# Clearing stores moved behind the twelfth group of gathers, first statistics ahead of the epsilon operations, and a dummy first root

## The edit

The fourteen clearing stores move from ahead of the third group of gathers to ahead of the group with index 12, and read a small zero tile of their own instead of the zeros that lie in a load buffer; the load into that buffer no longer waits for them. VectorE converts the indices and takes the statistics of block 0 first, and then does the epsilon operations, which have a semaphore of their own. ScalarE runs one root into an unused tile during setup.

```diff
+        no_rows = sb("no_rows", [P, D])
+        root_first = sb("root_first", [P, 1])
...
-            N_PARAMS = 2 * J + 1
+            N_PARAMS = 2 * J
...
             def scalar_setup(act):
-                act.dma_start(epst, epsilon...).then_inc(params, 16)
+                act.dma_start(epst, epsilon...).then_inc(eps_in, 16)
...
                 act.wait_ge(const, 4)
+                act.activation(root_first[:, :], lneps[:, 0:1], ACT.Sqrt)
...
             def clear_slots(pool):
+                pool.wait_ge(zeroed, 3)
                 for j in range(WT):
-                    pool.dma_start(table[N + j * P:N + (j + 1) * P, :], zeros[:, 0:D]).then_inc(s_sent[j], 16)
+                    pool.dma_start(table[N + j * P:N + (j + 1) * P, :], no_rows[:, :]).then_inc(s_sent[j], 16)
...
             def vector_setup(dve):
...
+                dve.memset(no_rows[:, :], 0.0).then_inc(zeroed, 1)
...
-                dve.wait_ge(params, 16 * N_PARAMS)
+                dve.wait_ge(indices, 16)
+                dve.wait_ge(dst_indices, 16)
+                for k, i in ((src_k, src_i), (dst_k, dst_i)):
+                    dve.tensor_copy(flat(k), flat(i)).then_inc(turned, 1)
+
+            def vector_gain(dve):
+                dve.wait_ge(eps_in, 16)
                 dve.tensor_scalar(eps1[:, 0:1], epst, 1.0, None, ALU.add).then_inc(sized, 1)
...
                 dve.wait_ge(sized, 6)
-                dve.wait_ge(indices, 16)
-                dve.wait_ge(dst_indices, 16)
-                for k, i in ((src_k, src_i), (dst_k, dst_i)):
-                    dve.tensor_copy(flat(k), flat(i)).then_inc(turned, 1)
...
                         if k == XR - 1:
                             sp.wait_ge(emptied, 16 * N_EMPTIED)
-                            for j in range(WT):
-                                sp.wait_ge(s_sent[j], 16)
...
                         if g == 2:
                             gpsimd_ramps(pool)
+                        if g == 12:
                             clear_slots(pool)
...
                     vector_setup(dve)
                     stats(0)
+                    vector_gain(dve)
                     chains(0, None)
```

More of the change, by code:

```diff
@@ L160, in preln_gin_then_gcn @@
         sign = sb("sign", [P, 2])
-        lneps = sb("lneps", [P, 1])
+        lneps = sb("lneps", [P, 1]); root_first = sb("root_first", [P, 1])
         cols = sb("cols", [P, 7])
@@ L329, in load_big @@
                 sp.dma_start(xb[u].rearrange("p c d -> p (c d)")[:, part], big_rows(x, XR * i + u)[:, part]).then_inc(n_xin[h][u], 16)
-            params = sem("params"); weights = sem("weights"); indices = sem("indices"); dst_indices = sem("dst_indices")
+            params = sem("params"); eps_in = sem("eps_in"); weights = sem("weights"); indices = sem("indices"); dst_indices = sem("dst_indices")
             cleared = sem("cleared"); const = sem("const"); zeroed = sem("zeroed"); marks = sem("marks")
@@ L372, in scalar_setup @@
             def scalar_setup(act):
-                act.dma_start(epst, epsilon.rearrange("(a d) -> a d", a=1).broadcast_to((P, 1))).then_inc(params, 16)
+                act.dma_start(epst, epsilon.rearrange("(a d) -> a d", a=1).broadcast_to((P, 1))).then_inc(eps_in, 16)
                 for w, t in ((W1, w1[:, :]), (W2, w2[:, :]), (Wl, wl)):
```

## The computation

```python
h = relu(layernorm(x))                                    # every row by itself
edge_feat = relu(edge_attr @ We + be)
agg = segment_sum(h[src] + edge_feat, dst, N)
h = (1.0 + epsilon) * h + agg
h = relu(batchnorm(h @ W1 + b1, g1, beta1))
h = relu(batchnorm(h @ W2 + b2, g2, beta2))
x = x + h
# layer 1: layernorm and relu again, messages weighted by the inverse roots of the degrees
x = x + segment_sum(norm[:, None] * h[col], row, N) @ W.T + b
```

## The kernel as it stood

| | |
|---|---|
| time, median of 3 runs | 1760.37 us (1757.84 to 1763.92) |
| profiled execution: its own time | 1763.48 us |
| profiled execution: span | 1761.7 us |
| VectorE busy | 1247.6 us, 71% |
| ScalarE busy | 1146.8 us, 65% |
| GpSimd busy | 1205.1 us, 68% |
| TensorE busy | 1311.4 us, 74% |

### Profiler output for the unedited kernel

One profiled execution on the slowest core, in us unless ns is written; L12 is line 12 of the kernel. 1 busy time (PEld: TensorE's weight loads), 2 busy tenths in 40 slices (PEclk: granted clock), 3 DMA queues, 4 the chain that ended last, 5 costly groups with the idle time before them and its releaser, 6 DMA issues.

```text
span 1761.7 us, 24384 instructions
## 1 busy us (share of the span) xinstructions
PE 1311.4 (74%) x5698; PEld 767.8 (44%) x5698; DVE 1247.6 (71%) x4734; ACT 1146.8 (65%) x1968; POOL 1205.1 (68%) x1017
## 2 busy tenths in 40 slices
PE   3566666448989899998999887767766777778660
PEld 1122222105555555553444444434433667667660
DVE  6899999977856444546778564545546999999960
ACT  4799999998967676776777665555555444444430
POOL 7666667834888888677676016656763688888887
PEclk9999655558989999999999999999999898999995
DMA  8899999974569999988666699999998456655653
GB/s 276 301 364 357 353 356 345 320 260 104 104 144 337 337 351 344 325 318 256 203 206 200 256 415 392 404 406 405 404 404 338 90 90 96 94 90 89 96 62 32
DMA packets 196649, 454.69 MB, mean 258 GB/s; under 512 B 44930, under 2 KB 96788, under 8 KB 190280
## 3 DMA queue, kind: packets, MB, share of 16 engines
q1 hardware_dynamic: 118802, 398.96, 61.3%
q0 software_dynamic: 75712, 53.26, 20.4%
q10 hardware_dynamic: 2016, 1.18, 0.2%
HBM read 285.58 MB, written 167.72 MB: 257 GB/s over the span
## 4 chain that ended last, share of the span: by engine, by line
DMA 26%; PE 21%; DVE 19%; issue 5%; ACT 3%; POOL 3%; SPq 1%; ACTq 0%; DVEq 0%; POOLq 0%
DMA work<-y_feature_major 10%; PE psum L1234 9%; DMA out_dram<-big 8%; DMA rows<-out_dram 7%; PE psum L1122 5%; PE psum L1079 3%; PE psum L1071 3%; POOL out_dram L1379 3%; DVE m_st L1413 2%; DVE work L1460 2%; DVE rows L1460 2%; DVE work L1447 2%; DVE rows L1447 2%; DVE work L1409 2%; DMA work<-in_dst_dram 1%
## 5 line engine op out<-in xcount | busy, mean ns | idle before, releaser
L217 POOL DMA_INDIRECT out_dram<-big,places x196 | 306.0, 1561 | 107.8 <-issue 92.0
L1379 POOL DMA_INDIRECT out_dram<-big,places x196 | 313.4, 1599 | 70.3 <-issue 60.2
L1367 POOL DMA_INDIRECT big<-out_dram,dst_i x196 | 199.0, 1015 | 211.8 <-issue 180.5
L1554 PE MATMUL psum<-work,w 128*128 128x512 f32 x392 | 199.0, 632 | 91.5 <-ACT work L1496 91.4
L557 POOL DMA_INDIRECT big<-in_x_dram,src_i x196 | 189.8, 969 | 87.8 <-issue 57.4
L814 POOL DMA_INDIRECT norm<-inv_sqrt_degree,src_i x196 | 185.0, 944 | 71.3 <-issue 71.3
L1388 DVE TENSOR_SCALAR work<-work,cols 128x1024 f32<-128x1024 f32 x98 | 75.3, 768 | 183.0 <-ACT work L1504 182.7
L1122 PE MATMUL psum<-work,w 128*128 128x512 f32 x392 | 186.0, 598 | 0.0
L1496 ACT ACTIVATE work<-work,bn_t,bn_s 128x1024 f32<-128x1024 f32 x66 | 81.8, 1240 | 151.5 <-DMA work<-y_feature_major 150.4
L1234 PE MATMUL psum<-work,w 128*128 128x512 f32 x392 | 170.7, 598 | 8.2 <-ACT work L1224 8.2
L689 ACT ACTIVATE big<-big,n_nm,n_rs 128x128 f32<-128x128 f32 x400 | 156.3, 484 | 0.3 <-DVE n_nm L606 0.3
(11 more groups left out here) (204 smaller groups left out, 2872.6 us busy)
## 6 DMA issues: line engine op xcount, KB each, us to landing
work<-y_feature_major SPq DMA_DIRECT2D x132, 512.0 KB, 6.3
rows<-out_dram SPq DMA_DIRECT2D x98, 512.0 KB, 6.3
rows<-in_x_dram SPq DMA_DIRECT2D x98, 512.0 KB, 12.4
out_dram<-big SPq DMA_DIRECT2D x73, 528.0 KB, 13.8
y_feature_major<-work SPq DMA_DIRECT2D x66, 512.0 KB, 5.4
big<-in_x_dram SPq DMA_DIRECT2D x50, 512.0 KB, 8.0
n_x<-in_x_dram SPq DMA_DIRECT2D x48, 512.0 KB, 8.1
out_dram<-big SPq DMA_DIRECT2D x24, 1024.0 KB, 5.9
```

Source lines behind the costliest of these rows:

```text
L217: pool.indirect_dma_start(out=table[:, :], out_offset=bass.IndirectOffsetOnAxis(ap=dest[:, t:t + 1], axis=0), in_=flat(msgs)[:, t * D:(t + ...
L1367: pool.indirect_dma_start(out=edge_rows[:, g * J + j, :], out_offset=None, in_=out[:, :], in_offset=bass.IndirectOffsetOnAxis(ap=dst_i[:, ...
L1379: pool.indirect_dma_start(out=out[:, :], out_offset=bass.IndirectOffsetOnAxis(ap=dest[:, n:n + 1], axis=0), in_=edge_rows[:, n, :], in_off ...
L1554: m = nc.tensor.matmul(psum[u % 2][:, h * BANK:(h + 1) * BANK], w2[:, :], feats[u % 2][:, h * BANK:(h + 1) * BANK], start=True, stop=True)
```

## On the chip

About level: a run takes 0.31% less time than it did.

The changed kernel took 1755.53 us (median of 20 runs, 1750.92 to 1761.98), the kernel before beside it 1761.45 us (20 runs): 5.9 us less. The ratio is 0.9969 with a 95% interval of 0.9959 to 0.9979, which is 3.7 to 7.2 us of 1761.45. The profiled execution took 1756.63 us with a span of 1754.9 us (1763.48 and 1761.7 us before).

The account below looks back on a forecast made before the run. VectorE was taken to set the pace in the layer-norm stage's first 60 us. 3.8 us (wait for gathers) plus 1.0 us (root and order, net) gave 4.8 us saved; likeliest time 1756.0 us, range 1751.0 to 1760.5 us.

Parts of the forecast that it names:

- the wait that ends: Start of layer-norm stage: VectorE's 3.77 us idle until 31.80 us for group 2's gathers goes, counted as 3.8 us.
- the dummy root: Start of layer-norm stage: takes the 1.28 us table load at 17.96 us off the chain; net 1.0 us with the new order.
- a pause of ScalarE of nearly 7 us: ScalarE's 6.96 us idle until 61.16 us hangs on TensorE waiting for VectorE, so it shifts too and the gain survives.
- likeliest 1756.0 us: Whole kernel: most likely time, range 1751.0 to 1760.5 us; faster by over 0.3% given 0.40, within 0.3% 0.51.
- The order of the statistics: First chain: statistics ahead of epsilon operations bring little, since edge-tile statistics can't start before the first gathers land.
- The cost of 0.3 us: First chain: epsilon operations (1.1 us) now follow the statistics instead of preceding them, about 0.3 us later by estimate.
- 0 to 2 us of late loads: Around 75 to 85 us: the moved clears (0.9 MB) meet DMA engines busy at 0.96, which may cost 0 to 2 us.
- The step to a slower kernel: Clears hold up the twelfth group's gathers until VectorE runs into them: gain lost, about 6 us more, 1766 us; slower 0.09.

## Review

### Why the prediction was right

**The main cause.** GpSimd spent 7.51 us issuing fourteen small stores that nobody needed yet, ahead of gathers that VectorE was about to wait for. With only these stores moved behind the twelfth group the kernel took 1755.72 us against 1760.88 us (ratio 0.9968, 0.9954 to 0.9982), as fast as with the whole change (0.9969). With them put back and the rest of the change kept, it took 1759.79 us against 1760.68 us (0.9997, 0.9987 to 1.0008). It is GpSimd's time that counts: with fourteen memsets in the stores' old place, which move no bytes, and the stores left behind the twelfth group, the gain was gone (1761.43 us against 1760.68 us, 1.0009, 0.9994 to 1.0025), and VectorE waited 6.08 us for the gathers, against 3.77 us in the kernel before and not at all in the changed one. SyncE's dropped wait for the stores is not the cause: it was dropped in both of these runs without the gain too.

**The sum.** The prediction was 3.8 us for the wait that ends, 1.0 us for the dummy root and the new order of the statistics together, 4.8 us in all, and that this carries through a pause of ScalarE of nearly 7 us, because TensorE, on which the pause hangs, waits for VectorE and so moves up too. It does: TensorE goes on at 51.76 us instead of 56.63 us, and the pause ends at 56.28 us instead of 61.16 us. The trace shows ScalarE's normalise of block 4 at 56.98 us instead of 61.85 us (4.87 us), and the end of the stage at 388.28 us instead of 393.33 us (5.05 us). The measured difference of the times, 5.9 us, has an interval of 3.7 to 7.2 us, which holds both; what lies between 5.05 and 5.9 us has no cause that these runs show, and needs none. That the time came within 0.5 us of the likeliest 1756.0 us is partly luck: the measured difference was 1.1 us larger than the sum, and the kernel before, measured beside it, was 1.1 us slower than the 1760.37 us that the prediction started from, and the two cancel.

**The order of the statistics** was forecast to bring nothing, because the first group's gathers land at about 15 us in any case. That is so: VectorE starts the node statistics of block 0 at 9.47 us instead of 12.35 us and then waits 2.49 us for those gathers, until 15.14 us. With the new order but no dummy root, the first chain closes at 20.07 us; with the old order and no root it closes at 20.12 us before and 19.77 us with the clears moved alone. The cost of 0.3 us that the prediction estimated is not told apart from that scatter. (The chain is the short run of VectorE's operations that ScalarE's norm waits for; its close is the start of the last of them.)

**The dummy root** takes the 1.28 us table load out of the first chain, as forecast: that chain closes at 19.13 us with it and at 20.07 us without it, and block 4 starts 1.03 us earlier. The Trainium skill ("ScalarE activation tables: per-element evaluation and per-set limits", section "What a function is on this engine") gives 1283 ns for a table load; the traces agree with 1.28 us. In the time of the kernel this microsecond was not seen: without the root it took 1754.93 us, ratio 0.9967 (0.9953 to 0.9981).

**The two small edits depend on the large one.** This the prediction did not say; it added the terms. With the stores in their old place the first normalise started 1.46 us earlier, and the wait for the third group's gathers grew from 3.77 us to 5.22 us: both ended at 31.80 us. The 1.0 us exists only once the gathers no longer set that moment.

**What was to eat the gain did not.** The prediction allowed 0 to 2 us of late loads, for the stores colliding with a busy DMA at 75 to 85 us. GpSimd issued them from 72.09 to 79.63 us. From the normalise of block 4 to the end of the last one it is 331.3 us in the changed kernel and 331.5 us before, while the same stretch differs by up to 2.7 us among all seven traces, so no loss is seen, and one of a microsecond or two could not be. The step to a slower kernel, VectorE running into late gathers behind the stores, did not come about. The prediction called them those of the twelfth group; the stores stand behind that group and hold up the thirteenth. GpSimd issues its gathers from 79.93 us, VectorE takes its statistics at 106.23 us without a wait, and there is no wait of VectorE for gathers from 55 us to the end of the stage.

**What stays open.** What the 0.9 MB of stores cost as traffic beside the first loads and gathers. With fourteen such stores sent early from ScalarE's queue, and the others left behind the twelfth group, the time was that of the kernel before (1761.18 us against 1760.68 us, ratio 1.0001), but that loss goes by another way: the queue took 14.56 us to issue them, which held up the first root, and VectorE waited 6.25 us for it. The third group's gathers landed 9.66 us after their issue in that run, against 7.89 us in the changed kernel, so traffic beside them is not without effect; it is one trace, and no time was measured for it alone. In the old place, ahead of the gathers, the stores' traffic hardly counted: 6.40 us from issue to landing with them, 6.28 us with the memsets.

### What to carry to other kernels

Look at what an engine issues just ahead of a transfer that another engine waits for: fourteen small stores cost 7.5 us of issue there, and moving them to a place where the gathers are issued some 20 us before they are used cost nothing that these runs can show. Small savings ahead of a wait are worth nothing until the wait itself is gone, so take the wait first, and don't add the terms up as if they were independent. Where the runs scatter by 0.3% to either side, judge an edit of a microsecond by a fixed point early in the trace and not by the time.

### What the runs showed of the hardware

Issuing the same fourteen 64 KB stores took GpSimd 7.5 us (0.54 us each, at 17.57 us and again at 72.09 us) and ScalarE's queue 14.56 us, from 7.80 us on, beside loads and stores of SyncE. On ScalarE the time is not even: the median is 0.62 us, the first nine took 0.47 to 0.74 us, and four of the last five, from 13.24 us on, 1.34 to 4.01 us. ScalarE issued its own small loads just before at 0.45 to 0.85 us each. Why the last stores took so long was not tried. The Trainium skill ("DMA: Bandwidth & Descriptors", section "Issuing engines are not separate DMA queues") says that spreading transfers over engines only saves the issuing engine's time, and that this time is usually small beside the transfer. Here GpSimd's 7.51 us of issue was the cost: with 8.08 us of memsets in its place, and no transfer, the gain was gone just as well.
